# Moving the DMAs that fill the last stage's dispatch buffer from the fourth stage to the sixth

**Trace summary.** One profiled execution on the slowest core, in us unless ns is written; L12 is line 12 of the kernel. 1 busy time (PEld: TensorE's weight loads), 2 busy tenths in 40 slices (PEclk: granted clock), 3 DMA queues, 4 the chain that ended last, 5 costly groups with the idle time before them and its releaser, 6 DMA issues.

```text
span 3309.1 us, 40974 instructions
## 1 busy us (share of the span) xinstructions
PE 2191.6 (66%) x13719; PEld 1374.3 (42%) x13719; DVE 1954.3 (59%) x5104; ACT 1105.5 (33%) x2021; POOL 1079.2 (33%) x1152
## 2 busy tenths in 40 slices
PE   0558988888636880038787878666667777412994
PEld 0445744444434660014444444344444444311663
DVE  6875478777732442025555555699988888640444
ACT  0333434344303330025555555322223344211441
POOL 8823122323266660000000000022233423375553
PEclk9878999999858995569898989788889999656997
DMA  4419200000011119960000000000000000111335
GB/s 136 134 57 183 36 17 9 17 9 9 3 40 40 39 39 189 200 109 0 13 1 13 1 1 1 0 1 0 1 13 14 8 14 8 60 52 55 82 81 183
DMA packets 213971, 154.49 MB, mean 47 GB/s; under 512 B 31523, under 2 KB 189928, under 8 KB 213763
## 3 DMA queue, kind: packets, MB, share of 16 engines
q1 hardware_dynamic: 181696, 103.71, 15.6%
q0 software_dynamic: 15456, 35.36, 3.2%
q10 hardware_dynamic: 16614, 12.80, 1.3%
HBM read 66.14 MB, written 86.45 MB: 46 GB/s over the span
## 4 chain that ended last, share of the span: by engine, by line
PE 38%; DVE 31%; POOL 10%; issue 6%; DMA 6%; SPq 5%; ACT 4%; ACTq 1%; POOLq 0%; DVEq 0%
SPq L1181 4%; DVE arena L345 4%; DVE arena L1064 4%; PE ps L2190 4%; POOL disp L2146 4%; DVE arena L1057 3%; PE ps L1480 2%; PE ps L1481 2%; DVE arena L925 2%; PE ps L1930 2%; POOL arena L1041 2%; DVE stats L301 2%; PE ps L1469 2%; PE ps L2210 2%; PE ps L779 2%
## 5 line engine op out<-in xcount | busy, mean ns | idle before, releaser
L345 DVE TENSOR_SCALAR arena<-x_res,mv,rs 128x128 f32<-128x128 f32 x512 | 195.1, 459 | 75.9 <-DMA disp<-arena 44.1
L358 PE MATMUL ps<-cst,arena 128*128 128x128 f32 x448 | 80.3, 339 | 206.0 <-DVE arena L345 105.6
L1502 POOL TENSOR_TENSOR arena<-arena 128x512 f32<-128x512 f32 x16 | 16.2, 1038 | 599.3 <-DVE arena L1619 402.1
L1064 DVE TENSOR_REDUCE arena<-arena 128x8 f32<-128x512 f32 x256 | 162.3, 675 | 66.7 <-ACT arena L1016 65.1
L1041 POOL TENSOR_TENSOR arena<-arena 128x512 f32<-128x512 f32 x64 | 90.8, 1419 | 334.8 <-DVE arena L1067 334.8
L1432 PE MATMUL ps<-arena,cst 128*128 128x512 f32 x32 | 24.1, 921 | 230.6 <-POOL arena L1502 205.0
L2153 POOL DMA_INDIRECT ydst<-arena x136 | 132.0, 971 | 108.3 <-DVE arena L2369 86.0
L1999 POOL TENSOR_TENSOR arena<-arena 128x256 f32<-128x256 f32 x128 | 82.1, 662 | 251.2 <-DVE arena L1067 251.2
L358 PEld LDWEIGHTS ps<-cst,arena 128*128 128x128 f32 x448 | 66.0, 177 | 218.6 <-issue 117.2
L2378 DVE TENSOR_TENSOR arena<-ps,arena 128x512 f32<-128x512 f32 x68 | 47.0, 692 | 184.5 <-ACT arena L2262 184.5
L932 PE MATMUL ps<-arena 128*32 128x64 f32 x4096 | 111.0, 235 | 67.9 <-POOL arena L1999 63.4
(11 more groups left out here) (357 smaller groups left out, 6271.4 us busy)
## 6 DMA issues: line engine op xcount, KB each, us to landing
disp<-blank SPq DMA_DIRECT2D x6, 8450.0 KB, 89.9
arena<-disp SPq DMA_DIRECT2D x204, 65.0 KB, 1.8
arena<-ctxT SPq DMA_DIRECT2D x48, 256.0 KB, 2.6
arena<-ydst SPq DMA_DIRECT2D x32, 256.0 KB, 5.2
arena<-in_upw POOLq DMA_DIRECT2D x9, 512.0 KB, 4.4
arena<-in_dnw POOLq DMA_DIRECT2D x9, 512.0 KB, 3.9
x_res<-in_x SPq DMA_DIRECT2D x16, 256.0 KB, 10.1
arena<-in_ctx SPq DMA_DIRECT2D x16, 256.0 KB, 4.5
```

Source lines behind the costliest of these rows:

```text
L345: last = dve.tensor_scalar((into or tile_of)(fl, u, t), fl.xs(i, u)[:, t * 128:(t + 1) * 128], mv[:, u, t, 0:1], rs[:, u, t:t + 1], ALU.su ...
L358: last = pe.transpose(fl.turned[u][:, t * 128:(t + 1) * 128], (source or tile_of)(fl, u, t), eye)
L1064: dve.tensor_reduce(sums(u, b), prob[u][buf].rearrange("p (h k) -> p h k", h=HP), AX, ALU.add).then_inc(bs["sum"], 1)
```

**Old kernel.**

| | before |
|---|---|
| time, median of 3 runs (lowest to highest) | 3306.23 us (3298.69 to 3308.24) |
| the profiled execution: its own time / its span | 3310.92 us / 3309.1 us |
| busy share of PE / DVE / ACT / POOL | 66% / 59% / 33% / 33% |
| share of the chain that ended last: SPq line 1181 | 4% |
| fill of `disp1`, two DMAs: issued from / longest until landed | 256.2 us / 89.0 us |
| fill of `disp`, four DMAs: issued from / median until landed | 1266.2 us / 92.1 us |
| context loads, issue to landing: least / median / most | 2.0 / 2.7 / 49.0 us |
| mean granted TensorE clock, share of full speed | 0.843 |

**Computes.**

```python
x = x + tanh(g_xattn[0]) * L0_xattn(ctx, ctx, LN(x))
x = x + tanh(g_ffn[0])   * L0_ffn(LN(x))              # butterfly
x = x + tanh(g_xattn[1]) * L1_xattn(LN(x), ctx, ctx, mask)
x = x + tanh(g_ffn[1])   * L1_ffn(LN(x))              # routed, 4 experts, top 1
x = x + tanh(g_xattn[2]) * L2_xattn(LN(x), ctx)       # 3 iterations over slots
x = x + tanh(g_ffn[2])   * L2_ffn(LN(x))              # quantised to FP4 in blocks of 16
x = x + tanh(g_xattn[3]) * L3_xattn(LN(x), ctx, ctx)
x = x + tanh(g_ffn[3])   * L3_ffn(LN(x))              # routed, 8 experts, top 2
```

**Patch.** The four DMAs that fill `disp` move from the end of the SyncE program of `l1f` to a new SyncE program of `l2f`, which first waits for the end of `l2x`. Sizes, source and semaphore are the same.

```diff
@@ l1f_sp
                 sp.dma_start(rows(back[n % 4], NT), y1dst.rearrange("(p t) f -> p t f", p=128)[:, NT * n:NT * n + NT, :])\
                   .then_inc(y_in1[n % 4], 16)
-            n = ROWS // 128 // PREFILL
-            blanks = disp.rearrange("(n p) f -> p n f", p=128)
-            for k in range(PREFILL):
-                sp.dma_start(blanks[:, k * n:(k + 1) * n, :], blank[:].unsqueeze(1).to_broadcast([128, n, ROW])).then_inc(padded, 16)
@@ before l2f_pool
+        def l2f_sp(sp):
+            after(sp, s4)
+            n = ROWS // 128 // PREFILL
+            blanks = disp.rearrange("(n p) f -> p n f", p=128)
+            for k in range(PREFILL):
+                sp.dma_start(blanks[:, k * n:(k + 1) * n, :], blank[:].unsqueeze(1).to_broadcast([128, n, ROW])).then_inc(padded, 16)
@@ block.sync
-            for program in (l0x_sp, l0f_sp, l1x_sp, l1f_sp, l2x_sp, l3x_sp, l3f_sp)[:(0, 1, 2, 3, 4, 5, 5, 6, 7)[NSTAGE]]:
+            for program in (l0x_sp, l0f_sp, l1x_sp, l1f_sp, l2x_sp, l2f_sp, l3x_sp, l3f_sp)[:NSTAGE]:
```

**Forecast.** The prediction took the SyncE queue, not an engine, to bound the stretch: 3306.2 us less 171.5 us of waiting, with nothing added for the fill in the quantised stage, gives 3134.7 us, predicted as 3135 us, range 3120 to 3150 us.

**Effect.** Faster: a run takes 5.2% less time than it did.

The changed kernel takes 3132.17 us (median of 4 runs, 3130.41 to 3134.25) against 3305.47 us (4 runs, 3298.69 to 3308.24): the ratio is 0.9479, with a 95% interval of 0.9462 to 0.9495. That is 173.3 us less. The profiled execution took 3131.53 us, with a span of 3129.7 us.

The account below looks back on a forecast made before the run.

Parts of the forecast that it names:

- That the queue and not an engine bounded the stretch: Between routed and slot stages, SyncE's issue of the four fills bounds the kernel; 176.6 us pass without computation the chain could use.
- That the load could be issued at once and would take 5 us: After the routed stage's adds, the context load issues at about 1269.7 us, squares begin at about 1274.7 us, giving back 171.5 us.
- That the load was issued at 1397.08 us and then took 48.97 us behind the fill's packets: Before the change, the slot stage's context load is issued only at 1397.08 us and takes 48.97 us behind the fill's packets.
- That the fill is free beneath the quantised stage: In the quantised stage the moved fill costs nothing; its semaphore is waited for only in the last stage.
- The inference from the butterfly stage: Butterfly stage: 128 matmuls took 14.29 us beneath a half-sized first fill, 14.31 us after it, so the fill's price is nothing.
- That the fill fits: The fill takes about 180 us and fits the quantised stage's 315 us, in which the queue has no load to issue.
- That the slot stage's clock might move: TensorE's granted clock may move a little in the slot stage, no longer starting after a long idle; hence the range's width.
- The other side: Quantised stage stands still while the fill holds the DMA engines, paying all 180 us: 3315 us; slower was given 0.01.

**Why the prediction was right.**

The changed kernel took 3132.2 us, 173.3 us less than before; the forecast was 3135 us, in a range of 3120 to 3150 us. The main cause: a fill of 34.6 MB (four DMAs that write padding rows to DRAM) stood ahead of a 256 KB context load in the SyncE queue, at a place where nothing else could be computed, and moving the fill to a stage that asks the queue for nothing took all of that wait away.

- **That the queue and not an engine bounded the stretch.** Right. From the last add of the routed stage to the first squares of the slot stage it was 177.3 us before and is 3.6 us after, which gives 173.7 us, all of the gain. With the fill kept in the same stretch but on ScalarE's queue, the stage's first four context loads were there by 1277.4 us with the DMA engines just as full (share 1.25 both times); so the order in one queue was the cause, not the load on the engines.
- **That the load could be issued at once and would take 5 us.** The moment was right; 5 us was too much. It landed in 2.66 us, and GpSimd started 2.8 us after the issue. The gain was put at 171.5 us and is 173.7 us there.
- **That the load was issued at 1397.08 us and then took 48.97 us behind the fill's packets.** Right in the sum, and less so in the reading: at 1397.08 us its issue began, and 44.20 of the 48.97 us are that issue, which is held; once it was through, the load landed in 4.8 us. With one of the four fill DMAs left at the old place, its issue took 0.39 us, but the issue of the load behind it was held for 40.97 us, it landed after 47.51 us, and the kernel took 3179.0 us, 46.8 us more than the changed one.
- **That the fill is free beneath the quantised stage.** Right. Last add to last add, the stage took 315.5 us before and 315.4 us after, with the DVE busy for 283.0 us in both. With twice the fill it took 317.0 us, as it did with one fill in the run beside it, and with none in another. The inference from the butterfly stage, where the groups of 128 matmuls took 14.29 us under a fill and 14.31 us without, carried over.
- **That the fill fits.** Right, and it is the condition of the gain: 176 us of fill, from the first issue to the last landing, in a stage of 315 us. Doubled, it no longer fitted, and the next context load paid: 3192.2 us, 59.7 us more.
- **That the slot stage's clock might move.** Hardly: over the stage's first 53.8 us the granted clock is 0.79 before and 0.83 after, over the whole stage 0.90 in both traces, and the stage took 680.3 and 679.7 us. The range was wider on this account than it had to be.
- **The other side**, a quantised stage that stands still while the DMA engines are full, did not show: with twice the fill and the DMA share at 1.25 throughout, the DVE kept its 283 us of work in that stage.

What stays open is why the routed stage ended 5.2 us earlier in the profiled execution of the changed kernel (1263.7 against 1268.9 us). The change touches nothing ahead of that point, and two executions of the changed kernel differ by 6.4 us at the same mark (1263.7 and 1257.3 us), so it need not have a cause in the change. The 173.7 us of the stretch make up the difference of the medians without it.

**What to carry to other kernels.**

A large DMA that nobody needs soon is paid for by the next small load in the same queue: the queue holds the issue of what comes next until the DMA ahead is nearly through, and that holds for the small load's own issue too (44.2 us here, against 0.32 us on an empty queue). So look in the chain of waits for a queue's issue line followed by a load with a landing far above its median, and move the large DMA to a stage in which that queue has nothing to load and which lasts longer than the transfer; putting the first loads ahead of it, in the old place, gets most of the gain (3157.6 us here) and still delays the second ones. Giving it to another queue frees the loads but holds that queue's engine for as long (140.8 us of ScalarE here), so it must be an engine that is not needed.

**What the runs showed of the hardware.**

- A DMA's issue can be short or long for the same bytes: the first of four fill DMAs of 8450 KB took 0.39 to 0.43 us to issue, each of the others 39 to 49 us, about as long as the queue needed to move one of them.
- The time from issue to landing contains such a held issue. Right behind a fill DMA, a 256 KB load's issue took 41.0 to 47.2 us in four traces, and it landed 4.8 to 6.5 us after that; with nothing large ahead the issue took 0.32 us and the landing came 2.66 us after its start.
- Two queues share the DMA engines without one waiting for the other's backlog: while ScalarE's queue kept them full, 256 KB loads on SyncE's queue landed after 9.0 us at most, against 49.0 us behind the same fill in one queue. The Trainium skill's page "DMA: Bandwidth & Descriptors", section "Issuing engines are not separate DMA queues", says that a second issuing engine saves only the time to issue, which it calls usually small. That it is issue time agrees with the traces, as the load's own issue fell from 44.20 us to 1.47 us at most; here it was not small, and the measurement decides.
- The speed of the same fill differed between comparisons, each a group of runs measured side by side: 39 to 45 us for a DMA's issue in one and 42 to 49 us in the others, 176 to 179 us and 192 to 196 us for the whole fill. A kernel that waits for the fill showed it (3305.5 and 3321.8 us), one that hides it did not (3132.2 and 3132.5 us).
